# The sync engine waits for ctx and WQ before it issues the gate weights and the later loads

## The edit

The sync engine issues x, ctx and WV as before, and then waits for two semaphores, that of ctx (its own load) and that of WQ (issued by the scalar engine), before it issues the gate weights and all that follows.

```diff
             sp.dma_start(xin[:], x_t).then_inc(x_in, 16)
             sp.dma_start(cin[:], ctx_t).then_inc(ctx_in, 16)
             sp.dma_start(w_v0[:], WV).then_inc(v0_in, 16)
+            sp.wait_ge(ctx_in, 16)
+            sp.wait_ge(wq0_in, 16)
             for i, (w, landed) in enumerate(((w_gate, gate_in), (w_up, up_w_in))):
                 sp.dma_start(ffn_in[:, i, :].rearrange("p (n d) -> p n d", d=P),
                              w.rearrange("(n p) d -> p n d", p=P)).then_inc(landed, 16)
```

## The computation

```python
x = x + tanh(g_xattn[0]) * L0_xattn(layernorm(x), ctx, ctx, WK, WV, WQ)      # causal softmax attention
x = x + tanh(g_ffn[0])   * L0_ffn(layernorm(x), w_gate, w_up, w_down)        # ternary weights, int8 activations
x = x + tanh(g_xattn[1]) * L1_xattn(layernorm(x), ctx, Wq, Wkv)              # softmax attention, no mask
x = x + tanh(g_ffn[1])   * L1_ffn(layernorm(x), norm_w, wq, keys, expert_down, expert_up)

# L0_ffn: every linear layer quantizes its input and its weights
wq = clip(round(w / mean(abs(w))), -1, 1) * mean(abs(w))
out = linear(silu(linear(x, w_gate)) * linear(x, w_up), w_down)

# L1_ffn: per token and head the 16 best of 32 x 32 experts
q = (rmsnorm(x) @ wq);  sim = q . keys;  top 16 of s1[i] + s2[j]
out = sum over heads, chosen experts: gelu(x . expert_down) * relu(score) * expert_up
```

## Baseline

| | |
|---|---|
| median time (2 runs) | 83.68 us (83.24 to 84.12) |
| the profiled execution | 83.03 us, span of its slowest core 81.5 us (cores 80.7 to 81.5) |
| granted TensorE clock | 1.0 on all cores but one (0.998) |
| busy share of the span | PE 87%, DVE 77%, ACT 51%, POOL 30% |
| chain that ended last | PE 58%, DVE 13%, issue 12%, ACT 6%, DMA 5% |
| DMA, read over the span | 3.80 MB |
| x, 128 KB: issue to landing | 2.7 us |
| WK / WQ, 64 KB each: issue to landing | 2.3 / 2.6 us |
| wq, two loads of 512 KB: issue to landing | 8.8 and 9.6 us |

### Its profile

One profiled execution on the slowest core, in us unless ns is written; L12 is line 12 of the kernel. 1 busy time (PEld: TensorE's weight loads), 2 busy tenths in 40 slices (PEclk: granted clock), 3 DMA queues, 4 the chain that ended last, 5 costly groups with the idle time before them and its releaser, 6 DMA issues.

```text
span 81.5 us, 2061 instructions; the slowest of 8 cores (80.7 to 81.5 us)
## 1 busy us (share of the span) xinstructions
PE 71.0 (87%) x591; PEld 58.6 (72%) x595; DVE 63.0 (77%) x280; ACT 41.4 (51%) x78; POOL 24.2 (30%) x43
## 2 busy tenths in 40 slices
PE   2979899899898998988978986999999994999880
PEld 2959688797797874677557564779786763999770
DVE  1452649888779886738999989698999899999730
ACT  0713556798788046365298899963184662000000
POOL 4436200060000032000689999960092000000000
PEclk9999999999999999999999999999999999999999
DMA  0768998981000000000000000000000000001001
GB/s 0 212 118 190 293 171 281 313 250 50 4 0 8 0 0 0 0 4 0 0 0 12 0 4 0 0 0 0 8 0 0 0 0 0 8 6 30 0 0 32
DMA packets 5409, 4.06 MB, mean 50 GB/s; under 512 B 277, under 2 KB 5014, under 8 KB 5398
## 3 DMA queue, kind: packets, MB, share of 16 engines
q1 hardware_dynamic: 5110, 3.80, 18.1%
q10 hardware_dynamic: 288, 0.13, 0.6%
HBM read 3.80 MB, written 0.13 MB: 48 GB/s over the span
## 4 chain that ended last, share of the span: by engine, by line
PE 58%; DVE 13%; issue 12%; ACT 6%; DMA 5%; DVEq 1%; another core or an unknown queue 1%; SPq 1%; ACTq 0%
PE summed L706 9%; PE work L706 7%; PE ring L722 5%; DMA cin<-in_ctx 5%; PE work L741 4%; PE ring L691 3%; PE ring L694 3%; DVE weight L1357 3%; PE ring L403 2%; PE summed L403 2%; DVE hh L1208 2%; PE ring L623 1%; PE ring L643 1%; ACT weight L795 1%; ACT sim L795 1%
## 5 line engine op out<-in xcount | busy, mean ns | idle before, releaser
L367 POOL TENSOR_TENSOR weight<-sim 128x1024 f32<-128x1024 f32 x6 | 11.3, 1908 | 4.9 <-DVE weight L1357 4.9
L1357 DVE SCALAR_TENSOR_TENSOR weight<-weight,theta 128x1024 f32<-128x1024 f32 (+1 forms) x11 | 12.4, 1181 | 0.1
L795 ACT ACTIVATE weight<-ring 128x1024 f32<-128x1024 f32 x8 | 8.2, 1022 | 2.3 <-PE ring L694 2.3
L706 PE MATMUL work<-ident,weight 128*128 128x128 f32 x64 | 7.6, 274 | 1.2 <-DVE weight L1357 1.2
L403 PE MATMUL summed<-warm_in 128*128 128x128 bf16 x73 | 6.9, 263 | 1.8 <-DVE warm_in L1025 1.6
L706 PEld LDWEIGHTS work<-ident,weight 128*128 128x128 f32 x64 | 7.0, 141 | 1.9 <-issue 1.7
L706 PEld LDWEIGHTS summed<-ident,weight 128*128 128x128 f32 x64 | 7.4, 141 | 1.2
L706 PE MATMUL summed<-ident,weight 128*128 128x128 f32 x64 | 8.1, 273 | 0.0
L403 PEld LDWEIGHTS summed<-warm_in 128*128 128x128 bf16 x73 | 6.2, 122 | 2.6 <-issue 2.2
L799 ACT ACT_TABLE_LOAD x4 | 5.1, 1283 | 2.1 <-DVE warm_in L1025 2.1
L1357 DVE SCALAR_TENSOR_TENSOR weight<-ring,theta,weight 128x1024 f32<-128x1024 f32 x4 | 5.1, 1280 | 1.2 <-ACT weight L795 1.1
(11 more groups left out here) (222 smaller groups left out, 163.4 us busy)
## 6 DMA issues: line engine op xcount, KB each, us to landing
wq_in<-in_L_ffn_wq SPq DMA_DIRECT2D x2, 512.0 KB, 9.2
down_in<-in_L_ffn_expert_down SPq DMA_DIRECT2D x1, 512.0 KB, 11.0
up<-in_L_ffn_expert_up SPq DMA_DIRECT2D x1, 512.0 KB, 11.3
ffn_in<-in_L_ffn_w_gate SPq DMA_DIRECT2D x1, 256.0 KB, 5.8
ffn_in<-in_L_ffn_w_up SPq DMA_DIRECT2D x1, 256.0 KB, 6.1
ffn_in<-in_L_ffn_w_down SPq DMA_DIRECT2D x1, 256.0 KB, 5.0
keys_in<-in_L_ffn_keys SPq DMA_DIRECT2D x1, 256.0 KB, 6.3
xin<-in_x SPq DMA_DIRECT2D x1, 128.0 KB, 2.7
```

Source lines behind the costliest of these rows:

```text
L367: tt(weight[:, u, :].rearrange("p (i j) -> p i j", j=NK), half[:, 0, :].unsqueeze(2).broadcast_to([P, NK, NK]), half[:, 1, :].unsqueeze(1) ...
L706: last = mm(sums[t][:, c, :], weight[:, u, c * P:(c + 1) * P], ident[:], start=(first and c % 4 == 0), stop=(final and c % 4 == 3), is_tra ...
L795: cp = lambda o, i: nc.scalar.activation(o, i, ACT.Copy)
L1357: stt(w[:, part], source[:, part], theta[:, t, h:h + 1], w[:, part], ALU.is_ge, ALU.mult).then_inc(selected, 1)
```

## Timing with the edit

The edit cost 1.5% of the run time.

The changed kernel takes 85.0 us (median of 11 runs, 84.44 to 86.78); the kernel before took 84.51 us (10 runs, 83.24 to 85.41). The ratio is 1.0146, 95% interval 1.008 to 1.0212: slower by about 1.5%, some 1.2 us. The ratio compares only the executions within 1.5% of the fastest of the same kernel, four of the ten before (mean 83.77 us) and eight of the eleven after (mean 84.99 us). The two medians themselves are 0.5 us apart: that the changed kernel is slower is clear, how much the slowest core loses, between 0.5 and 1.2 us, is less so.

The account below looks back on a forecast made before the run. Bound at the head by the TensorE and VectorE chain from ctx's landing, beside mostly busy DMA; up to 0.6 us gained, about 0.3 us lost twice, net 0.1 us slower: 83.8 us, between 82.7 and 85.1 us.

Parts of the forecast that it names:

- Ctx lands 0.6 us earlier: Head of the kernel: ctx, with only WV issued behind it, takes about 3.1 us and lands near 4.7 us.
- The sync engine's going on at 4.7 us: After ctx lands, the sync engine issues the gate weights, 2.1 us later than 2.58 us.
- The gate weights land near 8.4 us, as before: With free queues they need perhaps 3.7 us instead of 5.8 us, so VectorE starts L1108 where it did.
- 0.21 MB are missing, 0.8 us: Through 6.1 us, 0.46 MB move instead of 0.67 MB; the difference at about 250 GB/s is the loads' slide.
- expert_down lands near 19.2 us, inside its slack of 1.1 us: It landed at 18.4 us before, for first use at 19.56 us; the earlier front takes back up to 0.6 us.
- the sum: Up to 0.6 us gained at the front, about 0.3 us lost on wq and expert_down, as much on gate weights.
- The 0.6 us that the front was to give back: The gain of up to 0.6 us at the head, from ctx landing earlier and starting the chain earlier.
- The path named as the strongest way to a slower kernel: Every load slides 2.1 us or more, gate weights land past 10 us, both engines stall 1.2 to 1.7 us: 85.2 us.

## Looking back

### Why the prediction was wrong

The main cause, shown: holding the gate weights until ctx and WQ had landed left the DMA engines nearly empty from 4.1 to 6.1 us (28 GB/s instead of 183 in the mean over the cores). The loads behind slid, the first half of wq by 1.9 us and expert_down by 1.25 us, and on six of eight cores TensorE stood for wq, 0.6 to 1.6 us for its first half. With the two waits put behind the gate and up weights, so that 512 KB filled the stretch, the kernel took 1.0026 times the time before. With the changed kernel's loads and waits all kept, but TensorE transposing a tile that had long landed in the place of wq and expert_down, it took 1.0003 times. The change itself takes 1.0146 times. The median span of all cores tells the same without the ratio: 81.3 to 81.7 us before, 82.4 us with the change, 81.45 and 81.25 us in those two.

Point by point:

- The forecast was 83.8 us, no change, and 85.0 us was measured, 1.5% above the kernel before. The absolute number lies inside the range that was given, near its upper end of 85.1 us, but the direction that was forecast doesn't hold, since the interval of the ratio begins at 1.008. That 85.0 us lies in the range at all is partly luck: the forecast was made from two executions of the kernel before (83.24 and 84.12 us) and a profile of 83.03 us, and ten gave a median of 84.51 us.
- "Ctx lands 0.6 us earlier": ctx took 2.8 us instead of 3.2 us in the median over the cores, 0.4 us; WQ, which TensorE needs first, took 3.05 us instead of 2.95 us. TensorE began on ctx 0.2 us earlier, and at the transposes of the keys nothing of it was left (15.12 against 15.06 us). The sync engine's going on at 4.7 us held for ctx (4.70 us in the median), but on three cores, the slowest among them, WQ came last and held it to 5.35 to 5.44 us, which the prediction left out. There was little to protect: on the slowest core of the changed kernel, where only the first five loads were out, the slice from 2.1 to 4.2 us moved 209 GB/s, which is 0.43 of their 0.46 MB (before: 212 GB/s), and the 12 GB/s of the next slice the rest; the semaphores of ctx and WQ came at 4.3 to 5.4 us over the cores. The wait thus holds the queue through a stretch in which these loads have hardly a byte left to move. For transfers on the path from GpSimd, the Trainium skill says in "DMA: Bandwidth & Descriptors", "Anatomy of one DMA", that most of the fixed time is the receipt for the last byte, which the semaphore waits for. These loads are issued by the sync and scalar engines; the trace shows up to 1.2 us from the end of their full slice to the semaphore, and no run here shows what that time is made of.
- "The gate weights land near 8.4 us, as before": they took 3.6 us where 3.7 us was forecast, and landed at 9.0 us on the slowest core, at 8.2 us in the median over the cores (7.9 us before). Held, within 0.6 us. On the slowest core VectorE began to sum their magnitudes at 9.11 us, 0.6 us later than on the slowest core before, and in the medians TensorE still came to the keys on time.
- "0.21 MB are missing, 0.8 us": the right mechanism, mis-sized. In the mean over the cores the slice from 4.1 to 6.1 us alone is short by 0.32 MB; the one core that had been read moved 118 GB/s there, the others 152 to 221, so they had more to lose. And the shortfall goes on: the slice from 8.2 to 10.2 us moved 137 instead of 254 GB/s, and by 15 us 0.62 MB were missing, which is the 1.9 us of wq.
- The step that failed is the slack: "expert_down lands near 19.2 us, inside its slack of 1.1 us". The slack was read on the slowest core of the kernel before, which is the one whose TensorE was latest (it came to the keys at 15.69 us, the others at 14.88 to 15.29 us), and so the one with the most slack. On four of the other cores TensorE already waited 0.15 to 0.44 us for expert_down: slack zero. The slowest core (6) and one of the four (4), both before:

```profile
15.69 0.63 PE L576 MATMUL work<-ident,keys_in 128*128 128x128 f32 x4 [0.32 <-DVE xs L1100]
```

```profile
19.29 0.63 PE L521 MATMUL summed<-ident,down_in 128*128 128x128 f32 x4 [0.44 <-DMA down_in<-in_L_ffn_expert_down]
```

  Against a slide of 1.25 us that gives the loss. And wq, which the sum booked together with expert_down at 0.3 us, slid by 1.9 us against 0.9 us from its landing to its use, and TensorE's longest stand was for it: up to 1.60 us. The 0.6 us that the front was to give back were nothing at the keys.
- The path named as the strongest way to a slower kernel (all loads slide by the issue's 2.1 us, 85.2 us) is what happened to the later loads, at six to nine tenths of that slide: 1.25 us for expert_down and 1.9 us for wq. The gate weights didn't take part. Its own sum is off a little: expert_down at 20.5 to 21 us against 19.56 us is 0.9 to 1.4 us, where it says 1.2 to 1.7 us for both engines.

What is not settled: the share of the wait on WQ. With ctx alone waited for, the kernel took 1.0102 times the time before, and that interval overlaps the one of the full change. Nor is the loss on the slowest core well sized, and it did not come through wq and expert_down alone: of the two cores that came late to the keys, one had stood 0.98 us for Wkv, which landed 2.3 us later than before.

### What to carry to other kernels

A wait that holds a DMA queue back for the sake of an earlier load costs the bytes that the engines could have moved meanwhile, and the bill comes at the later loads that somebody waits for, not at the one held back: look for an empty slice in the DMA rates, and take as the slide of the later loads anything up to the slide of their issue (2.1 us here; wq slid by 1.9 us, where the one empty slice would give 1.1 us). Compare that with the gap from landing to use of every later load. With the wait put behind the bytes that are needed next, it was nearly free (1.0026 here against 1.0146). Which bytes counts: with the first half of wq in their place, needed only at 16 us, the kernel took 1.0549 times the time before. Read the slack on the cores where it is smallest: the slowest core of a profile can be the one with the most.

### What the runs showed of the hardware that was not expected

Behind a stand of TensorE of one microsecond its granted clock was down to half for some three. On core 7 of the changed kernel it stood 0.98 us for Wkv, which had landed at 12.0 us (9.7 us on this core before):

```profile
12.24 0.77 PE L562 MATMUL ring<-centre,w_in 128*128 128x128 f32 x2 [0.98 <-DMA w_kv<-in_L_xattn_Wkv]
```

and the granted clock of that core went down (third number from the end of each stretch):

```profile
10.00:12.00 2.00, 1.25 (x9) 0.88 (x7) 1.12 (x5) 1.28 (x6) 0.00 (x0) 1.00 1.00 202
12.00:14.00 2.00, 1.76 (x8) 1.79 (x9) 1.77 (x8) 0.26 (x1) 0.00 (x0) 0.52 1.05 201
14.00:16.00 2.00, 2.00 (x14) 2.00 (x13) 0.71 (x3) 0.85 (x4) 0.00 (x0) 0.62 0.92 260
16.00:18.00 2.00, 2.00 (x24) 1.99 (x23) 1.65 (x11) 1.74 (x4) 0.64 (x1) 1.00 1.03 326
```

The transposes of the keys began at 16.64 us there instead of 15.1 us. Stands of 1.0 to 1.6 us for wq at 16 us, on other cores, had no such fall behind them, so the stand alone doesn't decide it. "TensorE: Matmul & The Clock Gate", "What's actually happening", in the Trainium skill says that the clock has two levels and follows how busy the array was of late; the rows agree with the two levels: 0.50 from 13 to 15 us here, 1.00 from 16 us on, and values between only for stretches that hold a change.

The granted clock in the records isn't the whole of TensorE's speed in the first 10 us. Here are eight equal warm-up matmuls in the kernel with the waits behind the up weights, on core 1 (span 82.9 us) and on core 5 (span 80.7 us), both at a granted clock of 1.00:

```profile
7.70 1.06 PE L405 MATMUL summed<-warm_in 128*128 128x128 bf16 x8
```

```profile
6.25 0.61 PE L405 MATMUL summed<-warm_in 128*128 128x128 bf16 x8
```

Core 1 began on the keys at 17.0 us, core 5 at 14.9 us. Cores that come as late seem to be in most executions, whatever the kernel: in 13 executions of the kernel before, the slowest core's span was 82.8 us in the median and the fastest's 80.7 us, while the profiled one (81.5 us on its slowest core) had none. In this kernel, with the waits behind the up weights, the three cores whose ctx or WQ landed at 5.7 us or later came to the keys at 16.8 to 17.0 us, the other five (5.0 us or earlier) at 14.9 to 15.3 us; in the changed kernel with other data on TensorE it was again the three with the latest landings (5.6 to 6.4 us against 4.9 us or earlier) that came at 16.9 to 17.5 us. In the changed kernel itself it was less clean: core 2, with its last landing at 5.28 us, came at 16.37 us, core 3, with 5.38 us, at 15.29 us. So the landing of ctx and WQ, which the waits were meant to speed up, may be worth 2 us to a core; no run moved it alone, and that it is the cause is not shown.

A late core has more slack to wq and expert_down, though not always enough. Here the three did not wait for wq; with ctx alone waited for, core 1 came to the keys at 17.05 us, still stood 1.1 us in all for wq and expert_down, and had a span of 83.7 us. That may be why the slowest core lost less than the median core. It was not tried.
